# A scan written out without its loop and breaks, the choice of tokens moved into its stage, first columns fetched by the stage in front, and the last block ended within its last stage

**Profile.** The page is one execution under the profiler, slowest core; times in us unless marked ns, Lnnn a source line. Parts: engine busy times, 40 slices in busy tenths (PEclk is TensorE's granted clock), DMA queues, the critical chain, the costliest instruction groups (busy, mean ns, idle before and its releaser), DMA issues. The chain is left out here.

```text
span 3161.2 us, 37444 instructions
## 1 busy us (share of the span) xinstructions
PE 2375.8 (75%) x9949; PEld 1014.4 (32%) x10040; DVE 2268.5 (72%) x5999; ACT 1679.6 (53%) x3012; POOL 937.2 (30%) x988
## 2 busy tenths in 40 slices
PE   6666164543486999867999998976877888868886
PEld 2121054433133444323333333322332111224443
DVE  6999399999566666546565555658848999657776
ACT  3344143322364666643121217855668999777775
POOL 0222366554033555302000004420012000038785
PEclk8777555556697999978999998988988999989999
DMA  3111574431445666423111103310003111101110
GB/s 122 53 53 53 133 132 84 84 55 19 128 151 145 130 133 117 81 82 110 31 30 31 29 17 81 98 36 0 0 32 102 42 47 42 26 29 34 34 31 37
DMA packets 295089, 211.28 MB, mean 67 GB/s; under 512 B 155080, under 2 KB 263544, under 8 KB 294392
## 3 DMA queue, kind: packets, MB, share of 16 engines
q1 hardware_dynamic: 258304, 191.96, 23.0%
q0 software_dynamic: 19712, 14.96, 3.6%
q10 hardware_dynamic: 16896, 2.36, 0.5%
HBM read 136.18 MB, written 62.52 MB: 63 GB/s over the span
## 5 line engine op out<-in xcount | busy, mean ns | idle before, releaser
L2910 ACT ACTIVATE ca_pw<-ca_ps,ca_mx 128x512 f32<-128x512 f32 x512 | 342.8, 932 | 9.4 <-DVE ca_mx L2946 9.4
L2784 DVE CUSTOM_DVE_ANT_0 mx_sums<-mx_ps,w_w2f 128x512 f32<-128x512 f32 (+3 forms) x512 | 220.4, 486 | 153.9 <-PE mx_ps L2762 153.9
L2946 DVE TENSOR_REDUCE ca_mx<-ca_ps 128x1 f32<-128x512 f32 x512 | 311.1, 673 | 1.9 <-PE ca_ps L2876 1.9
L2741 PE MATMUL gm_ps<-gm_h,w_w2f 128*128 128x512 f32 x512 | 245.4, 612 | 0.0
L2910 ACT ACTIVATION_READ_ACCUMULATOR ca_pw<-ca_ps,ca_mx 128x1 f32 x512 | 231.0, 451 | 0.0
L2876 PE MATMUL ca_ps<-qs,ks 128*128 128x512 bf16 x482 | 167.4, 397 | 53.0 <-ACT ca_pw L2910 35.4
L2472 ACT ACTIVATE ta_pw<-ta_ps,w_cst 128x1280 f32<-128x1280 f32 x128 | 168.0, 1322 | 34.7 <-PE ta_ps L2353 34.5
L2816 ACT ACTIVATE gm_h<-gm_ps,w_w2f 128x512 f32<-128x512 f32 x64 | 44.0, 688 | 253.1 <-PE gm_ps L2741 253.1
L2191 ACT ACTIVATE at_pw<-at_ps 128x1280 f32<-128x1280 f32 x128 | 154.8, 1236 | 29.9 <-PE at_ps L2156 29.9
L2611 DVE TENSOR_TENSOR ta_pw<-ta_pw,w_cst 128x384 f32<-128x384 f32 x128 | 70.7, 552 | 132.6 <-ACT ta_pw L2472 130.4
L2518 POOL DMA_INDIRECT Acc<-XN,f_idx x64 | 104.6, 1634 | 154.6 <-DVE XN L2582 140.0
(11 more groups left out here) (577 smaller groups left out, 6429.4 us busy)
## 6 DMA issues: line engine op xcount, KB each, us to landing
Pd<-s_p SPq DMA_DIRECT2D x64, 384.0 KB, 3.1
ex_w<-e_w SPq DMA_DIRECT2D x48, 256.0 KB
Qd<-rp_q SPq DMA_DIRECT2D x4, 2048.0 KB, 10.0
ss_ellb<-Rd SPq DMA_DIRECT2D x32, 256.0 KB, 3.2
ta_qs<-Pd SPq DMA_DIRECT2D x32, 192.0 KB
ta_ks<-Pd SPq DMA_DIRECT2D x32, 192.0 KB
SX<-Qd SPq DMA_DIRECT2D x44, 128.0 KB
GX<-Qd SPq DMA_DIRECT2D x44, 128.0 KB
```

The costliest lines, as they stand in the source:

```text
L2741: last = pe.matmul(mps[:, f, :], W(("h1", "h2")[n - 2])[:, j * 512 + f * 128:j * 512 + (f + 1) * 128], src[:, j, :], start=(j == 0), stop= ...
L2784: last = v.tensor_tensor_reduce(out=sums[:, u, at:at + n], in0=ps[:, u, at:at + n], in1=K["w2f"]("down")[:, T - n:T], scale=-1.0, scalar=3 ...
L2910: act.activation(pw[:, h % BUF, jk, :], ps[:, (h * NB + jk) % BANKS, :], ACT.Exp, bias=mx[:, h % H, jk:jk + 1], accum_out=z[:, h % H, jk:j ...
L2946: v.tensor_reduce(mx[:, h % H, jk:jk + 1], ps[:, q % BANKS, :], AX.X, ALU.max, negate=True).then_inc(S["top"], 1)
```

**Timings so far.**

| what | value |
|---|---|
| median of three | 3155.56 us (3155.34 to 3161.03) |
| the profiled execution | 3162.88 us |
| its span | 3161.2 us |
| busy share of the span: PE, DVE, ACT, POOL | 75%, 72%, 53%, 30% |
| last store of the stage in front issued (L408) | 338.57 us |
| first fetch of the scan issued (L474) | 359.15 us, 11 fetches in 9.64 us |
| products of the first half segment (L517 to L525) | 379.31 to 386.18 us |
| longest waits of VectorE in the scan | 27.5 us at its start, three of 3.4 us at most between turns |
| last addition of experts by GpSimd issued (L506) | 779.08 us |
| next stage's first fetch (L738) | 811.04 us |
| gates of the last stage (L3694) | from 3147.00 us, 3.90 us for four parts, behind a table load of 1.28 us |

**Task.**

```python
def step(S, inp):
    r_, w_, k_, v_, kk_, b_ = inp
    sab = jnp.einsum('bhvk,bhk->bhv', S, kk_)
    S = S * jnp.exp(w_)[:, :, None, :] + sab[..., None] * b_[:, :, None, :] + v_[..., None] * k_[:, :, None, :]
    y = jnp.einsum('bhvk,bhk->bhv', S, r_)
    return (S, y)
...
vals, idx = jax.lax.top_k(logits.T, cap)
w = jax.nn.softmax(vals, axis=-1)
xg = xf[idx]
h = jax.nn.gelu(jnp.einsum('ecd,esdm->ecsm', xg, W1) + b1[:, None], approximate=False)
y = jnp.einsum('ecsm,esmk->ecsk', h, W2) + b2[:, None]
...
s = _L3_attn_ref(xn, ...)
g = _silu(_L3_ffn_ref(xn, ...))
x = x + s * g
```

**Change tried.**

- The last turn of the stage in front fetches the first 96 of 128 rows of the scan's first columns, ahead of its last stores; SP and ScalarE fetch the other 32 rows when the scan's stage begins. The two pairs of buffers of that stage swap places.
- The choice of tokens runs at the start of the scan's stage instead of in a stage of its own; its indices and weights are read in place.
- The scan has no loop and no drain between segments: outputs of a segment's last pair are made beside the first pairs of the next. Each segment has its own `chain` semaphore. The layout is made in halves, and VectorE makes two of the three products of the first half segment.
- In the last stage VectorE gates and adds each block of 512 columns, in the turn behind its own, and SP stores it; `update_phase` is gone.

```diff
 def rwkv_pre_phase(nc, K):
...
-        qs = [[tile[:, 0], tile[:, 1]], lent]
+        qs = [lent, [tile[:, 0], tile[:, 1]]]
...
+                if i == IT - 1:
+                    for n in range(2):
+                        for a in range(LANES):
+                            sp.wait_ge(S[f"stored{n}"][a], 16 * (IT // 2 - n))
+                    first_columns(sp, K, slice(0, EARLY), early)
+                    sp.wait_ge(early, 16 * USED)
...
 def scan_and_experts_phase(nc, K):
...
+            first_columns(sp, K, slice(EARLY, 128), S["loaded"][0], range(0, USED, 2))
...
-            with sp.Fori(0, IT) as i:
+            for i in range(IT):
...
-                    g.tensor_copy(idx[:, e:e + 1], IDX[:, bass.ds(i * EL + e, 1)]).then_inc(X["idx"][e], 1)
...
+                if i == 0:
+                    g.wait_ge(S["laid"][0], 1)
+                    g.tensor_tensor(vk[:], *both(1, 0, slice(0, HP)), ALU.mult).then_inc(V["second"][0], 1)
...
-                    v.wait_ge(chain, count)
-                    sums(CP - 2).then_inc(chain, 1)
-                    output(CP - 1, 0).then_inc(chain, 1)
-                    output(CP - 1, 1).then_inc(chain, 1)
-                    v.wait_ge(chain, count + 3)
-                    sums(CP - 1).then_inc(chain, 1)
-                    v.wait_ge(chain, count + 4)
-                    v.sem_clear(chain)
-                    v.nop().then_inc(S["steps"][a], 1)
...
+            for n in range(PAIRS):
...
+                if n and m % HP == 0:
+                    v.nop().then_inc(V["used"][1 - half], 1)
...
+                if n >= CP and m == 2:
+                    done("ysum", n - 3)
+                    v.nop().then_inc(S["steps"][1 - a], 1)
...
-                act.activation(lay[:, a].rearrange("p m q n -> p (q n) m"), land[a].rearrange("p q n m -> p (q n) m"),
-                               ACT.Copy).then_inc(S["laid"][a], 1)
+                for half in range(2):
+                    rows = slice(half * HP, (half + 1) * HP)
+                    act.activation(lay[:, a, rows].rearrange("p m q n -> p (q n) m"),
+                                   land[a][:, :, :, rows].rearrange("p q n m -> p (q n) m"),
+                                   ACT.Copy).then_inc(S["laid"][a], 1)
...
+            first_columns(act, K, slice(EARLY, 128), S["loaded"][0], range(1, USED, 2))
...
 def ssm_phase(nc, K, out_to):
...
-            def finish(i):
-                act.wait_ge(S["sps"], i + 1)
-                act.activation(SX[:, i * T:(i + 1) * T], ps[:, 7, :], ACT.Copy).then_inc(S["s"], 1)
+            def block_gate(i):
+                act.activation(GX[:, i * T:(i + 1) * T], GX[:, i * T:(i + 1) * T], ACT.Silu).then_inc(S["gx"], 1)
...
+            def finish(i):
+                here = slice(i * T, (i + 1) * T)
+                v.wait_ge(S["sps"], i + 1)
+                v.wait_ge(S["gx"], i + 1)
+                v.tensor_tensor(SX[:, here], ps[:, 7, :], GX[:, here], ALU.mult).then_inc(S["s"], 1)
+                v.wait_ge(S["s"], i + 1)
+                v.tensor_tensor(X[:, here], X[:, here], SX[:, here], ALU.add).then_inc(S["sum"], 1)
```

More of the change, by code:

```diff
@@ L414, in scan_and_experts_phase @@
 def scan_and_experts_phase(nc, K):
-    cst, Xt, Acc, IDX, WGT = K["cst"], K["Xt"], K["Acc"], K["IDX"], K["WGT"]
+    cst, Xt, Acc, IDX, WGT, best, at = K["cst"], K["Xt"], K["Acc"], K["IDX"], K["WGT"], K["BEST"], K["AT"]
     w1d, w2d, b1d, b2d = K["A"]["e_w1"], K["A"]["e_w2"], K["A"]["e_b1"], K["A"]["e_b2"]
     Qd, Yd = K["Qd"], K["Yd"]
-    H, N = 16, 8
+    N = 8
+    R = 64 + E
     Qh = Qd.rearrange("q b (h n) t -> q (b h) n t", n=N)
-    CP = 32
     IT = M // CP // LANES
-    USED = VV + 2
+    SEG = IT * LANES
     EL = E // IT
     EG = 3
+    part = lambda a: slice(64 * a, 64 * a + E)
     with ExitStack() as ctx:
@@ L430, in scan_and_experts_phase @@
         V = sems(nc, ctx, "rsv", "first second vk used", 2)
+        P = sems(nc, ctx, "ch", "atf turned side flipped at2 val first diff gated rows neg e rsum w cols idx wgt")
         zeroed = sems(nc, ctx, "rs", "zeroed")["zeroed"]
-        chain = sems(nc, ctx, "rsc", "chain")["chain"]
+        chain = sems(nc, ctx, "rsc", "chain", SEG)["chain"]
         HP = CP // 2
-        land = [K[n][:, 0:USED * N * CP].rearrange("p (q n m) -> p q n m", n=N, m=CP) for n in ("SX", "GX")]
+        land = [landing(K[n]) for n in ("SX", "GX")]
         lay = ctx.enter_context(nc.sbuf_tensor("rs_lay", [128, LANES, CP, USED, N], F32))
@@ L445, in scan_and_experts_phase @@
         y = ctx.enter_context(nc.sbuf_tensor("rs_y", [128, LANES, N, 2, CP], F32))
-        X = sems(nc, ctx, "ex", "w xg idx fetched tps xgt hps h yps y added", EL)
+        atf = ctx.enter_context(nc.sbuf_tensor("ch_atf", [R, CAP], F32))
+        t = ctx.enter_context(nc.sbuf_tensor("ch_t", [128, 2, R], F32))
+        val = ctx.enter_context(nc.sbuf_tensor("ch_val", [128, E], F32))
+        first = ctx.enter_context(nc.sbuf_tensor("ch_first", [128, E], F32))
+        second = ctx.enter_context(nc.sbuf_tensor("ch_second", [128, E], F32))
+        diff = ctx.enter_context(nc.sbuf_tensor("ch_diff", [128, E], F32))
+        w = ctx.enter_context(nc.sbuf_tensor("ch_w", [E, CAP], F32))
+        small = ctx.enter_context(nc.sbuf_tensor("ch_small", [E, 3], F32))
+        X = sems(nc, ctx, "ex", "w fetched tps xgt hps h yps y added", EL)
         biases = sems(nc, ctx, "exb", "biases")["biases"]
@@ L460, in scan_and_experts_phase @@
         ye = ctx.enter_context(nc.sbuf_tensor("ex_y", [CAP, EL, C], F32))
+        turnedps = tps[:, :, 0:R]
+        flips = yps[:, 0, 0:2 * E].rearrange("p (n e) -> p n e", n=2)
+        rowsps, colsps = yps[0:E, 1, 0:CAP], yps[:, 1, 256:256 + E]
         block = ctx.enter_context(nc.Block())
@@ L468, in _ @@
         def _(sp):
+            first_columns(sp, K, slice(EARLY, 128), S["loaded"][0], range(0, USED, 2))
             sp.dma_start(b1[:], b1d).then_inc(biases, 16)
-            with sp.Fori(0, IT) as i:
+            for i in range(IT):
                 for a in range(LANES):
-                    sp.wait_ge(S["laid"][a], i)
-                    for q in range(USED):
-                        sp.dma_start(land[a][:, q], Qh[q, :, :, bass.ds((i * LANES + a) * CP, CP)]).then_inc(S["loaded"][a], 16)
+                    if i or a:
+                        sp.wait_ge(S["laid"][a], 2 * i)
+                        for q in range(USED):
+                            sp.dma_start(land[a][:, q], Qh[q, :, :, (i * LANES + a) * CP:(i * LANES + a + 1) * CP]
+                                         ).then_inc(S["loaded"][a], 16)
                     for group in groups(a):
                         for e in group:
+                            n = i * EL + e
                             sp.wait_ge(X["yps"][e], i)
-                            sp.dma_start(w1[:, e], w1d[i * EL + e].rearrange("s d m -> d s m")).then_inc(X["w"][e], 16)
-                            sp.dma_start(w2[:, e], w2d[i * EL + e].rearrange("s m k -> m s k")).then_inc(X["w"][e], 16)
-                            sp.dma_start(b2[:, e], b2d[0:1, bass.ds((i * EL + e) * C, C)]).then_inc(X["w"][e], 16)
+                            sp.dma_start(w1[:, e], w1d[n].rearrange("s d m -> d s m")).then_inc(X["w"][e], 16)
+                            sp.dma_start(w2[:, e], w2d[n].rearrange("s m k -> m s k")).then_inc(X["w"][e], 16)
+                            sp.dma_start(b2[:, e], b2d[0:1, n * C:(n + 1) * C]).then_inc(X["w"][e], 16)
         @block.gpsimd
@@ L486, in fetch @@
                 for e in group:
-                    g.wait_ge(X["added"][e], 16 * i)
-                    g.nop(nofuse=True)
-                    g.tensor_copy(idx[:, e:e + 1], IDX[:, bass.ds(i * EL + e, 1)]).then_inc(X["idx"][e], 1)
-                for e in group:
+                    n = i * EL + e
                     g.wait_ge(X["tps"][e], i)
-                    g.wait_ge(X["idx"][e], i + 1)
                     g.nop(nofuse=True)
                     g.indirect_dma_start(xg[:, e, :], None, Xt,
-                                         bass.IndirectOffsetOnAxis(ap=idx[:, e:e + 1], axis=0)
+                                         bass.IndirectOffsetOnAxis(ap=IDX[:, n:n + 1], axis=0)
                                          ).then_inc(X["fetched"][e], 16)
@@ L505, in add, with both @@
                     g.nop(nofuse=True)
-                    g.indirect_dma_start(Acc, bass.IndirectOffsetOnAxis(ap=idx[:, e:e + 1], axis=0),
+                    g.indirect_dma_start(Acc, bass.IndirectOffsetOnAxis(ap=IDX[:, n:n + 1], axis=0),
                                          ye[:, e, :], None, compute_op=ALU.add).then_inc(X["added"][e], 16)
+            def both(q, a, rows):
+                return (lay[:, a, rows, VV + q, :].unsqueeze(3).to_broadcast([128, HP, N, N]),
+                        lay[:, a, rows, KV + q, :].unsqueeze(2).to_broadcast([128, HP, N, N]))
             def products(i, a, half):
                 rows = slice(half * HP, (half + 1) * HP)
```

(251 more changed lines are left out.)

19 lines of the change are left out of this document (12 added, 7 removed).

**After the run.** Change in run time: -1.6%.

| | us |
|---|---|
| before, median of four executions (one more than in the table further up) | 3156.89 (3155.34 to 3161.03) |
| after, median of four executions | 3107.43 (3106.62 to 3109.94) |
| ratio | 0.9843, 95% interval 0.9826 to 0.986 |
| profiled executions, before and after | 3162.88 and 3108.21 |
| their spans | 3161.2 and 3106.5 |

What follows compares the result with a forecast made beforehand. VectorE's chain was taken to set the end: the scan, then the gate and additions at the program's end. Savings of 19 + 21.5 + 13 = 53.5 us gave 3102 us, range 3093 to 3113.

Steps and rivals of the forecast that it cites:

- Start of the scan: From the choice's beginning at 352.12 to the scan's first operation at 386.21: scan begins by about 367, 19 us less.
- Breaks: Drains, jumps and stops at each half segment inside VectorE's scan: nearly all of 21.5 us goes.
- End: From the last block's result to the last addition's end, 14.65 us: some 1.4 us remain, 13 us less.
- the seven blocks ahead: Products and sums of the other seven blocks: fit into gaps where VectorE waits for TensorE, charged nothing.
- The experts: Work beside the scan, on GpSimd: loses its copies of indices, starts 30 us earlier and stays hidden.
- The way to the other side: In the scan, slower instruction feed or added waits: pairs take 1.78 us instead of 1.54, time 3163 us; chance 0.02.

**Why the prediction was right, and where its steps were off.**

The kernel was forecast at 3102 us, within 3093 to 3113, and took 3107.43. It became faster because VectorE, which sets the end of the scan's stage and of the program, lost three stretches in which it did none of its chain: 18.5 us ahead of the scan, 20.5 us of breaks inside it, and 12.5 us behind the last block. The largest is shown by a run of its own: with VectorE's scan alone written out, the scan took 397.0 us instead of 417.4, with fetches, layout and the other engines as they were, and the kernel 3136.5 us against 3159.1. So is the end: with only the gates, sums and stores moved by blocks into the last stage, the kernel took 3143.5 us. Of the start only the fetch ahead has a run of its own; its other parts are read from rows.

- Start of the scan, forecast at 19 us less: 18.5, by two errors that nearly cancel, so that this term's fit is luck. The layout was expected about 8 us behind the choice's beginning and came 5.94 behind it. Two products and their sum were expected to take 3 us on two engines and took 6.0, hardly less than the 6.9 of GpSimd alone. GpSimd's product, 1.96 us alone in the kernel before, took 3.62 beside VectorE's of 1.98, so that the two ran nearly one behind the other, and VectorE's sum of 2.10 us waited 1.8 us for it. The Trainium skill says so in "SBUF — State Buffer", section "Who interferes with whom": an instruction of VectorE with both inputs in SBUF and one of GpSimd that reads SBUF share a port, and the later one stands still until the earlier ends. The trace agrees: 3.62 is VectorE's 1.98 and another 1.64, little less than the 1.96 alone. ScalarE's second half layout ran at the same time, but it isn't the cause as far as rows show: where such a half layout runs beside GpSimd's sum later in the scan (416.25 and 416.28), the sum takes 2.88 us, and 2.85 to 2.87 without. The new order with all products on GpSimd wasn't tried.
- The forecast left open what the early fetch itself brings. With all rows fetched at the stage's start, the scan began only 3.7 us later behind the choice's beginning; by the rows, issuing the fetch beside the choice instead of behind it is worth 7.1 us and the second queue 3.2.
- Breaks, forecast at 21.5 us: 20.5. With the outputs of a segment's last pair ended before the next segment (a drain), and no loop, the scan took 8.0 us more, so drains are the smaller part; the loop's three jumps were 9.0. The forecast took the whole rest to vanish; the first operation of each half segment still comes 0.56 us behind the last state instead of 0.47, some 1.4 us for fifteen halves.
- End, forecast at 13 us: 12.5. The last product and sum came as forecast, 1.41 us in place of 14.65. The last store was taken to follow unchanged, but from the last sum to the end of the span it is 4.15 us instead of 3.45. The forecast charged nothing for the seven blocks ahead, and with the new end alone the last stage from its first operation to the last block's result was 337.7 us long, against 337.2 and 337.9 in two kernels with the old end.
- The experts stayed hidden: GpSimd's last addition is issued at 736.57, 23 us before the scan ends.
- The way to the other side, a pair fed more slowly from a longer program or held up by its added waits, didn't come: 1.54 us a pair, looped or written out.

The terms sum to 51.5 us, 2 less than the forecast's 53.5; the medians show 49.5 with an interval of 44 to 55. What separates the last two isn't settled and lies within the spread: the stretch from the scan's end to the last stage's first operation, whose code is the same in all kernels, took between 1994.4 and 2003.8 us in the traces of six kernels.

**What to carry to other kernels.**

Where one engine's chain sets a stage, add up what separates the steps of that chain, at its beginning, at its breaks and at its end, and price each by rows; here three such sums gave 53.5 us, where the traces show 51.5 and the medians 49.5. Before fetching ahead, see what can run beside the fetch: here the choice beside it was worth 7.1 us, and the fetch ahead another 3.7. Two engines that share elementwise work aren't twice as fast for it: here two products and a sum took 6.0 us shared and 6.9 on one engine, as the products ran nearly one behind the other.

**What the runs showed of the hardware that was not expected.**

A jump back in VectorE's loop kept the engine idle for up to 3.41 us, 10.1 for three, where a segment's end inside the body left it idle for 0.36 us, though the same wait for the last sum stands at both. Written out, with the same waits for layout and products, the scan had no such stall. The Trainium skill's "Advanced Engine Details and Errata", section "Control Flow Timing", gives about 0.108 us for a compare and branch. The stall is some thirty times that, so the branch by itself is a small part of it. The Trainium skill's section "ISA Cache" on that page speaks of a cache of two lines of 256 instructions. The loop's body has 64 pairs of 8 operations, 512 without its waits. Whether the jump's target had to be fetched anew, no run here shows.

The opening, whose code is the same, differed by 3.6 us between the two traces: the first product of TensorE in the stage ahead of the scan began at 50.26 before and at 46.63 after. The four kernels of the experiments lie between 46.77 and 47.80, so the execution of the kernel before is the one that stands out.
